# Cross attention: two of the next head's four score tiles move one key step later

### Which function is being tuned?

```python
sim = jnp.einsum('bhid,bhjd->bhij', qn, kn)
sim = jnp.where(full_mask[:, None, None, :], sim, neg)
attn = jax.nn.softmax(sim.astype(jnp.float32), axis=-1).astype(sim.dtype)
out = jnp.einsum('bhij,bhjd->bhid', attn, v)
...
return out @ W_out + b_out
```

### Which lines change?

The score tiles 2 and 3 of head h+1 are issued in key steps 4 and 5 of head h, where they stood in steps 3 and 4. Each still stands behind the transposes of its step and ahead of the value products of its step. As all engines take their order from the same list, the maxima and exponentials of these tiles move with them.

```diff
@@ def head_order():
-    score_steps = (0, 1, 3, 4)
+    score_steps = (0, 1, 4, 5)
```

### What does the profiler show before the change?

One profiled execution on the slowest core, in us unless ns is written; L12 is line 12 of the kernel. 1 busy time (PEld: TensorE's weight loads), 2 busy tenths in 40 slices (PEclk: granted clock), 3 DMA queues, 4 the chain that ended last, 5 costly groups with the idle time before them and its releaser, 6 DMA issues.

```text
span 388.4 us, 5263 instructions; the slowest of 8 cores (385.8 to 388.4 us)
## 1 busy us (share of the span) xinstructions
PE 365.3 (94%) x1870; PEld 300.5 (77%) x1870; DVE 257.6 (66%) x422; ACT 208.0 (54%) x340; POOL 156.2 (40%) x154
## 2 busy tenths in 40 slices
PE   3999999899999999999999999999999999999972
PEld 2788888798878888888888888877877777777752
DVE  4777587553377634434488777787788787776784
ACT  4533215834356322332241764679997988984372
POOL 4100011754020977421225287822144554562465
PEclk9999999999999999999999999999999999999998
DMA  7839999943103423333330205586793345000002
GB/s 182 281 108 254 252 283 269 212 169 109 26 4 108 131 91 105 108 110 108 108 108 2 26 31 175 116 251 165 216 232 82 72 117 122 1 3 0 2 0 108
DMA packets 25669, 47.06 MB, mean 121 GB/s; under 512 B 2526, under 2 KB 4959, under 8 KB 25644
## 3 DMA queue, kind: packets, MB, share of 16 engines
q1 hardware_dynamic: 25644, 46.73, 43.0%
HBM read 33.87 MB, written 9.96 MB: 113 GB/s over the span
## 4 chain that ended last, share of the span: by engine, by line
PE 76%; DVE 10%; ACT 6%; issue 4%; DMA 2%; POOL 1%; SPq 0%; POOLq 0%; DVEq 0%; ACTq 0%
PE psum L1491 15%; PE psum L1493 15%; PE psum L1492 15%; PE psum L1645 5%; PE psum L1792 5%; PE psum L1543 3%; PE psum L1806 3%; PE psum L1807 2%; DVE negative_max L1409 2%; ACT probabilities L1042 2%; PE psum L1531 2%; DMA x_rows<-in_x 2%; PE psum L1523 1%; PE psum L1629 1%; DVE oT L1425 1%
## 5 line engine op out<-in xcount | busy, mean ns | idle before, releaser
L758 POOL TENSOR_TENSOR gelu_l<-gelu,gelu_h 128x512 fp32r<-128x512 f32 x16 | 21.8, 1365 | 50.6 <-DVE gelu_h L1322 50.6
L1792 PEld LDWEIGHTS psum<-packed_constants,probabilities 128*128 128x128 f32 x256 | 30.3, 140 | 13.9 <-DVE prT_l L1414 5.0
L1409 DVE TENSOR_REDUCE negative_max<-psum 128x1 f32<-128x1024 f32 x32 | 38.7, 1214 | 3.2 <-PE psum L1785 2.9
L1792 PE MATMUL psum<-packed_constants,probabilities 128*128 128x128 f32 x256 | 38.8, 275 | 1.7 <-DVE prT_l L1414 1.1
L1056 ACT ACTIVATE prT_h<-psum 128x512 fp32r<-128x512 f32 x64 | 36.8, 598 | 6.6 <-PE psum L1792 4.8
L824 POOL TENSOR_TENSOR prT_l<-prT_whole,prT_h 128x512 fp32r<-128x512 f32 x16 | 20.6, 1290 | 48.6 <-ACT prT_whole L1061 44.1
L1042 ACT ACTIVATE probabilities<-psum,negative_max 128x1024 f32<-128x1024 f32 x32 | 35.7, 1116 | 7.6 <-DVE negative_max L1409 7.6
L1414 DVE TENSOR_TENSOR prT_l<-psum,prT_h 128x512 fp32r<-128x512 f32 x48 | 31.8, 685 | 11.1 <-ACT prT_h L1056 11.1
L1001 ACT ACTIVATE gelu<-psum,packed_constants 128x512 f32<-128x512 f32 x16 | 11.1, 691 | 48.7 <-PE psum L1493 48.7
L1097 DVE TENSOR_TENSOR w_l<-raw_weights,w_h 128x1024 fp32r<-128x1024 f32 x16 | 27.0, 1695 | 6.0 <-ACT w_h L865 6.0
L1322 DVE CAST gelu_h<-gelu 128x512 fp32r<-128x512 f32 x16 | 8.6, 539 | 31.7 <-ACT gelu L1001 31.5
(11 more groups left out here) (278 smaller groups left out, 997.4 us busy)
## 6 DMA issues: line engine op xcount, KB each, us to landing
raw_weights<-in_L_attn_mlp_w SPq DMA_DIRECT2D x8, 1024.0 KB, 6.2
k_stack<-attention_q_k SPq DMA_DIRECT2D x12, 256.0 KB, 4.7
q_stack<-attention_q_k SPq DMA_DIRECT2D x24, 128.0 KB, 4.9
k_head<-k_halves SPq DMA_DIRECT2D x10, 256.0 KB
q_head<-q_halves SPq DMA_DIRECT2D x18, 128.0 KB
raw_weights<-in_L_attn_qkv_w SPq DMA_DIRECT2D x4, 512.0 KB, 9.5
raw_weights<-in_L_xattn_W_kv SPq DMA_DIRECT2D x2, 1024.0 KB, 6.9
k_masked<-k_halves SPq DMA_DIRECT2D x5, 256.0 KB
```

Source lines behind the costliest of these rows:

```text
L758: pool.tensor_tensor(g_l[:, g % GR, :], g_f[:, g % 2, :], g_h[:, g % GR, :].bitcast(F32), ALU.subtract).then_inc(gl_ready, 1)
L1409: dve.tensor_reduce(nmax[:, n:n + 1], bank[:, b:b + 2, :].rearrange("p a k -> p (a k)"), AX, ALU.min).then_inc(max_ready, 1)
L1792: ins = pe.transpose(bank_of(name)[:, t * P:(t + 1) * P], pr[:, m % 2, t, k * P:(k + 1) * P], ident[:, :])
```

### How fast was the old version?

| | before |
|---|---|
| time, median of 3 (range) | 391.24 us (390.08 to 391.45) |
| time of the profiled execution | 390.21 us |
| its span, slowest core | 388.4 us |
| TensorE busy, span | 365.3 us (94%) |
| VectorE, ScalarE, GpSimd busy | 257.6, 208.0, 156.2 us |
| 266 to 346 us: TensorE, ScalarE, VectorE busy of 80 us | 77.8, 70.1, 64.1 us |
| maximum of a score tile (L1409), x32 | 1214 ns each |
| exponentials of a score tile (L1042), x32 | 1116 ns each |
| high part of a transposed tile (L1056), x64 | 598 ns each |
| low part on VectorE (L1414), x48 | 685 ns each |

### What happened to the run time?

Run time went up by 1.4%.

The changed kernel takes 396.76 us at the median against 391.35 us for the kernel before in the same session, a ratio of 1.0138 (95% interval 1.0121 to 1.0155), so 5.4 us slower. The profiled execution took 396.86 us. Some timed executions of either kernel fell into a disturbed state of the chip (up to 415 us here); the medians in this document count them, the ratios leave them out.

What follows compares the result with a forecast made beforehand. The prediction took TensorE, ScalarE and VectorE as all nearly full in the cross attention, so only order counts; 1.0 us in three heads, 0.3 in three and 0.2 in head 0 made 4.1 us, giving 395.2 us, range 391.3 to 398.5.

Steps and rivals of the forecast that it cites:

- Direction and size: Cross attention, about 266 to 346 us: only order counts, clock stays full, 4.1 us more; slower 0.66.
- The tile that goes behind the value product: Cross-attention heads: one score tile, about 0.95 us, goes behind the product, adding about 0.9 us before the next head's first transpose.
- a smaller backlog: After the late tile, ScalarE and VectorE have less work queued, which gives back about 0.3 us.
- The longest wait for the bank: Before the change, two score tiles fill the time until the output leaves its bank; TensorE waits 0.8 us at the longest.
- The end of the head: Tile filled near 307.7, then maximum (1.2 us), copy and exponentials (1.1 us) end near 310.2; next transpose was at 309.22.
- slack: End of a head before the change: last exponentials end at 308.95, only 0.3 us ahead of the next head's first transpose.
- Terms per head: Cross attention: 1.0 us in each of three heads, 0.3 in three with a normalisation between, 0.2 in head 0.
- The way to a faster kernel: Maxima and exponentials spread evenly, copies earlier, waits of about 0.4 us a head vanish: 3 us less, 388.2 us; faster 0.14.

### Why was the prediction right, and where its terms were not?

The main cause of the measured outcome: the last score tile's exponentials end too late for the next head's first transposes. TensorE waits 0.55 us for them in each of seven heads, 3.8 us, a wait that the profile of the kernel before does not list. They are late for two reasons at once: the tile is filled after the first two value products, so that its maximum ends late, and in ScalarE's order they stand behind the copy of a transposed tile that TensorE issues later still. Both holds were lifted with TensorE's order kept: the tile's maximum was taken over 256 in place of 1024 columns, and its exponentials were put one copy earlier on ScalarE. The kernel then took 1.0027 of the time before in place of 1.0138, and the seven heads ahead of the last one took 83.85 us in place of 88.55 (82.46 before). With only the maximum shortened it stayed at 1.0151, with only the exponentials moved at 1.0144, and the short maximum in the kernel before gave 1.0002.

- **Direction and size.** Forecast were 4 us more, from order alone, at a full clock. Measured were 5.4 us (396.8 against 391.4), with the same matmuls, a granted clock of 1.00 and 5.2 us more of TensorE's idle time in the seven heads. Right. That the sum came so near is in part luck: every term was too small, together 4.1 for 6.1 us, and 0.6 us came back outside these heads. (The terms on 391.24 us also add up to 395.3, not to the 395.2 that was stated.)
- **The tile that goes behind the value product.** The forecast said that the previous head's output leaves its PSUM bank, which the present head's value products fill next, too late for the product to move forward, so that the tile lengthens the rest of the head by about 0.9 us, in three heads. This holds. Counted from the head's first transpose, the product moved forward by only 0.2 us (7.68 to 7.49 us; the forecast gave 0.3 us back for a smaller backlog), and it waits 0.61 us for the bank where it waited about 0.2. With the value products put behind the last tile again, each of these three heads took 0.84 us less (the kernel as a whole did not, at 1.0131, as a new wait of 0.71 us for a bank came up in each of the three heads with a normalisation). With the tile left behind them but no late exponentials, each took 0.6 to 0.7 us more than in the kernel before. The longest wait for the bank that the forecast read in the kernel before, 0.8 us, was not in these heads but in the last one, where no score tile fills the time; in these it was 0.2 us.
- **The end of the head.** The forecast named the chain fill, maximum, copy, exponentials, first transpose, and let it end at 310.2 us. Counted from the value product the exponentials end 5.07 us on, which is 310.3 us on the same scale. That this fits is luck in part: 310.2 leaves only 0.2 us for a copy of 0.6 us, and it fits because the copy runs beside the maximum and not behind it (maximum ending 311.60, copy of key tile 6 about 311.8, exponentials from 311.77), so that to lift one alone gained nothing. The forecast took the 0.28 us between exponentials and transposes for slack, which they are not. It gave what the end adds no number; its sum has room for about 0.4 us in a head without a normalisation (0.9 + 0.4 - 0.3 = 1.0) and for 0.2 in head 0, and the wait was 0.55 us in every head.
- **Terms per head.** Forecast: 1.0 us in the three heads without a normalisation, 0.3 in the three with one, 0.2 in head 0. Measured: 1.2 to 1.4, 0.4, and 1.1. Head 0 was the most mis-sized term: it has no wait for the output's bank, but it has the wait for the last exponentials as every head has, and with no late exponentials it lost only 0.4 us. In it the transposes of the third, fourth and fifth key tiles now follow each other with no score tile between, and those of the fifth wait 1.04 us for a bank of their ring; in the kernel before a score tile waited 0.39 us in that place.
- **The way to a faster kernel.** The forecast's rival was that a more even spread would remove small waits of about 0.4 us a head, 3 us in all. No row gives such waits: TensorE's whole idle time in the seven heads was 2.2 us. Those for the low parts of transposed tiles (what their rounded copies leave over) did go (three of about 0.27 us, 0.8 us), and with no late exponentials the heads that had them were 0.3 us shorter each than before; the spread alone moved the exponentials to where they are waited for.
- **What tile 2 does.** Moved alone, it cost 1.0109, which the forecast's reasons do not give: two tiles again fill the time ahead of the value product. The reason is ScalarE's order, in which tile 2's exponentials fell behind a later copy and pushed tile 3's back. With them one copy earlier the same TensorE order took 1.001 of the time before.

With both holds lifted 1.4 us remain in the seven heads. They are 0.4 us in head 0 and 1.9 us in the three heads with the wait for the output's bank, less 0.9 us in the three with a normalisation.

### What carries over to other kernels?

Where one list orders several engines, moving an item on it moves its successors on the other engines too, sometimes by more than one step through their own rules of holding back; read for each engine what the item now stands behind, and when that is issued. When two holds end within 0.2 us of each other, an experiment that shortens one says nothing about whether the chain matters; lift both, and run a control in the kernel before. Price a wait by a pair of kernels and not by its length in the profile: with the last maximum shortened in the kernel before, three waits of 0.54 us came up and the seven heads took the same time to 0.02 us. The Trainium skill, Perfetto Trace Analysis (Optimization Strategy), advises to find the gap on the busy engine and what it waits for; here that named the exponentials at once (3.8 us), and the step from their name to their cause took the order of the engine that runs them.

### What did the runs show of the hardware?

ScalarE starts an instruction shortly before the one ahead of it is shown as ended: the copy of 0.60 us at 311.28 is followed by the exponentials at 311.77, 0.49 us on. A chain added up from durations alone comes out about 0.1 us too long at each such place. The transposes that follow the last exponentials begin 0.28 us after these end (311.77 + 1.11 = 312.88 to 313.16), with the read of the sums in between. In the changed kernel this is so in all eight heads, and in the kernel before in seven of eight (308.95 to 309.22 at the end of head 3; 0.47 us ahead of head 1). So what the forecast took for 0.3 us of slack in the kernel before was none: its exponentials were ready just as TensorE came to the end of its own work (last matmul of the value products shown to 309.18, transpose at 309.22), and any delay of them had to show.
